# A masked-attention kernel on one core: VectorE's negative masks moved directly behind its positive masks

**Profiler page.** How to read it: one execution, slowest core, us unless ns; L and a number is a source line. 1 busy time by engine, 2 the same in 40 slices (tenths; PEclk the granted TensorE clock), 3 DMA queues, 4 the chain that set the end, 5 groups by cost and what they waited for, 6 DMA issues and landing times. The chain is left out here.

```text
span 2531.2 us, 87246 instructions
## 1 busy us (share of the span) xinstructions
PE 2425.5 (96%) x39896; PEld 2279.5 (90%) x39896; DVE 2298.7 (91%) x2225; ACT 2175.5 (86%) x2611; POOL 2.9 (0%) x18
## 2 busy tenths in 40 slices
PE   5899899999999999999999999999999999999996
PEld 2444499999999999999999989999999999999996
DVE  5676789999999999999999999999999999999997
ACT  1288899999988999988999889999889999899995
POOL 0000000000000000000000000000000000000000
PEclk9999899999999999999999999999999999999998
DMA  6678764544755546755546565456564455332210
GB/s 190 206 224 267 245 245 144 196 172 165 282 185 188 184 144 217 246 193 188 174 160 233 204 230 183 144 186 234 190 232 168 162 199 194 135 133 80 101 61 35
DMA packets 261058, 463.16 MB, mean 183 GB/s; under 512 B 14664, under 2 KB 186696, under 8 KB 242248
## 3 DMA queue, kind: packets, MB, share of 16 engines
q1 hardware_dynamic: 260688, 457.55, 52.8%
HBM read 387.71 MB, written 69.80 MB: 181 GB/s over the span
## 5 line engine op out<-in xcount | busy, mean ns | idle before, releaser
L1095 PE MATMUL ps<-shared 128*128 128x130 f16 x36864 | 2136.1, 220 | 49.0 <-DVE z L788 27.2
L1095 PEld LDWEIGHTS ps<-shared 128*128 128x128 fp8e4 x36864 | 2111.5, 98 | 56.7 <-issue 56.7
L477 ACT ACTIVATE shared<-z,n 128x1024 int8<-128x1024 f32 x864 | 915.3, 1137 | 12.6 <-PE ps L1095 10.5
L477 ACT ACTIVATE shared<-s1b,n 128x1024 int8<-128x1024 f32 x864 | 916.4, 1138 | 6.7 <-PE ps L1095 6.6
L744 DVE TENSOR_TENSOR shared<-shared,adjt 128x2048 int32<-128x2048 int32 x288 | 658.4, 2286 | 106.5 <-ACT shared L477 106.0
L752 DVE TENSOR_TENSOR shared<-shared,adjt 128x2048 int32<-128x2048 int32 x288 | 657.6, 2283 | 0.0
L732 DVE TENSOR_SCALAR shared<-s1b,sc 128x1024 int8<-128x1024 f32 x288 | 202.8, 746 | 4.5 <-PE ps L1095 4.5
L732 DVE TENSOR_SCALAR shared<-z,sc 128x1024 int8<-128x1024 f32 x288 | 202.8, 746 | 0.0
L640 DVE TENSOR_SCALAR adj_f<-adj_in 128x2048 uint8<-128x2048 int32 x144 | 175.6, 1220 | 14.5 <-PE ps L1004 13.9
L1068 PE MATMUL ps<-shared 128*128 128x512 f32 x384 | 168.8, 596 | 0.0
L473 ACT CAST z<-ps 128x512 int32<-128x512 f32 x120 | 69.3, 577 | 109.9 <-PE ps L1004 109.9
(11 more groups left out here) (104 smaller groups left out, 637.2 us busy)
## 6 DMA issues: line engine op xcount, KB each, us to landing
shared<-v_scratch SPq DMA_DIRECT2D x144, 1040.0 KB, 8.5
adj_in<-in_adj_dram SPq DMA_DIRECT2D x144, 1024.0 KB, 6.8
adjt_scratch<-z SPq DMA_DIRECT2D x120, 256.0 KB, 6.9
adjt<-adjt_scratch SPq DMA_DIRECT2D x30, 1024.0 KB, 9.0
v_scratch<-z SPq DMA_DIRECT2D x12, 1040.0 KB, 6.2
z<-in_x_dram SPq DMA_DIRECT2D x48, 256.0 KB, 2.8
s1b<-negs_scratch SPq DMA_DIRECT2D x24, 512.0 KB, 6.5
z<-negs_scratch SPq DMA_DIRECT2D x24, 512.0 KB, 6.7
```

The lines of the kernel that those rows point to most:

```text
L477: return act.activation(cmp_i8[s % 3][:, c * IB:(c + 1) * IB], s1b[n % 2], ACT.Sign, bias=n2[:, h, s * SEG + c:s * SEG + c + 1])
L1095: return pe.matmul(ps[:, r // PER_BANK, at:at + REG], m[:, c * IB + t * P:c * IB + (t + 1) * P], V[hp][:, s * SEG + c, sg], start=first, s ...
```

**Timings so far.**

- time, median of 3 runs: 2535.68 us (2534.48 to 2536.32)
- the profiled execution's own time: 2533.09 us
- its span: 2531.2 us
- granted TensorE clock, mean: 0.989 of full speed
- TensorE matmul busy: 2425.5 us (96%)
- VectorE busy: 2298.7 us (91%)
- ScalarE busy: 2175.5 us (86%)
- L744 AND, 288 times: 658.4 us, 2286 ns each
- L752 XOR, 288 times: 657.6 us, 2283 ns each
- L732 compare, 576 times: 405.6 us, 746 ns each

**Reference program.**

```python
h = jnp.einsum('ni,hif->hnf', x, W)                 # 8 heads, 512 -> 64
s1 = jnp.einsum('hnf,hf->hn', h, a1)
s2 = jnp.einsum('hnf,hf->hn', h, a2)
scores = leaky_relu(s1[:, :, None] + s2[:, None, :], negative_slope=0.2)
scores = jnp.where(adj[None] > 0, scores, NEG_BIG)  # adj: 6144 x 6144 of 0 and 1
att = softmax(scores, axis=-1)
out = elu(concat_heads(jnp.einsum('hnm,hmf->hnf', att, h)))
return layernorm(x + out)
```

**Change tried.** In VectorE's loop over segments, the call that makes the negative mask of segment s moves ahead of the call that compares VectorE's two tiles of segment s + 1. The operations and their waits are the same.

```diff
                         if s == 1 and n:
                             join(n - 1, 1)
+                        take_negative(n, s)
                         if n * NSEG + s + 1 < NHEADS * NSEG:
                             compare(n + (s + 1) // NSEG, (s + 1) % NSEG)
-                        take_negative(n, s)
                     if b < NB - 1 and s % 2 == 0:
                         cast_unit(UNITS + UPH * n + s // 2)
```

**Forecast.** The prediction took a loop through VectorE and ScalarE, about as long as TensorE's head, as the bound. Five pairs, 0.55 us a head less 0.1 us slack, over 39 heads gave 17.6 us: 2553 us, range 2540 to 2566.

**Effect.** Change in run time: +0.82%.

| | before | after |
|---|---|---|
| time, median | 2535.08 us (2534.33 to 2536.32, 4 runs) | 2555.89 us (2555.12 to 2556.6, 4 runs) |
| ratio to before | | 1.0082, 95% interval 1.0064 to 1.0099 |
| span of the profiled execution | 2531.2 us | 2553.6 us |
| granted TensorE clock, mean | 0.989 | 0.987 |

A forecast was written before the change was run, and what follows sets the result against it.

The forecast's parts named there:

- The size of one pair: On VectorE, an instruction right behind one it needs loses a 0.08 us overlap and gains a 0.03 us gap: about 0.11 us.
- The five pairs: In VectorE's part of the loop, five neighbours made dependent were to cost 0.55 us a head.
- Which pairs count: In the VectorE-ScalarE loop: AND to XOR in segments 4, 5, 0 and 2, and comparison to AND in segment 0.
- The slack of 0.1 us a head: In the loop, some 0.1 us of the 0.55 us a head was to find slack, leaving 0.45 us.
- How many heads pay: In the five blocks other than the last, about 39 heads were to pay 0.45 us each, 17.6 us.
- the first head of the last block: The last block, having no casts, was to have slack for all of the 0.55 us a head.
- The gain of the earlier mask: TensorE's waits for the negative mask: at most 6.2 us to gain, mostly turning into waiting for the join.

**Why the prediction was right, and which term was too small.**

**The main cause: neighbours on VectorE that depend on each other no longer overlap, and VectorE sits in a loop that sets the pace.** With the old order and two needless completion waits added at the same places, the kernel took 2557.95 us against 2536.46 for the kernel before, 21.5 us more; the change itself cost 20.8 us. With the new order and a negative mask that doesn't read the positive one, it took 2539.69 us. So the order is not the cause; the waiting for the neighbour's completion is. The loop runs from VectorE's AND of segment 4 to the next head's division, and from there over ScalarE back to the AND of segment 4. Its part on ScalarE took 7.60 us before and after; its part on VectorE went from 37.61 to 38.30 us, and a head from 45.21 to 45.90, the same 0.69 us.

**The size of one pair.** The prediction took 0.11 us, from an overlap of 0.08 us that goes and a gap of 0.03 us that comes. For AND to XOR that held: gaps of 0.03 to 0.04 us, so 0.12 us at most. For comparison to AND it was too small: the gap was 0.10 us, and the pair cost 0.19 us. This is the mis-sized term. The five pairs in a head's loop, four of 0.12 and one of 0.19 us, come to about 0.66 us instead of 0.55. With the negative mask made without the positive one, the gap behind the comparison was the only one left in the loop, and the heads in which VectorE had no slack grew by 0.21 us. The trace of before already held a larger dependent gap than the one that was used, 0.10 us between the two additions to the output (L820 and L823).

The traces show an overlap of 0.08 us between neighbours in VectorE's loop that don't wait for each other, and none between those that do. By the Trainium skill, Perfetto Trace Analysis, section Optimizing Scalar/DVE Operations, an instruction's fixed overhead is profiled at about twice its engine-busy part, since the half for the write acknowledgement overlaps with the next instruction. The trace agrees that there is an overlap, of 0.08 us.

Waits alone, with the same instructions in the same order, cost 21.5 us here. By the Trainium skill, VectorE: DVE Perf Modes, section The DRAIN you can't avoid, eight chained copies took the same time with a semaphore after each as with one after the last, so that it cost nothing extra there. In this kernel the measurement differs, and it decides.

**Which pairs count.** The prediction named the loop: from segment 4 VectorE works without a gap to the next head's division, the division releases ScalarE, and its comparisons release VectorE's segment 4. It counted the pairs of segments 4, 5, 0 and 2 and left out those of 1 and 3, and that was right. With the new order in segments 1 and 3 alone the kernel took 2537.64 us, which can't be told from the 2536.46 of before. In segment 3 the cost went into a wait for ScalarE, which shrank from 1.87 to 1.74 us.

**The slack of 0.1 us a head.** The prediction gave no row for this term; it came out at 0.14 us. In every second ordinary head of the kernel before, VectorE stood idle for 0.20 us in the loop, waiting for ScalarE, where it overlapped by 0.08 us in the others, so the loop was 0.28 us longer in those heads. After the change all took 45.90 us in the mean: the short ones grew by 0.70 us, the long ones by 0.39 in the mean, 0.55 together. The 0.04 us beyond the five pairs fit the 0.01 us by which an AND or XOR behind such a gap is longer (2.29 us in place of 2.28).

**How many heads pay.** The prediction had 39 heads of 0.45 us. In the traces 39 heads carry the loss, 19.9 us together, 0.51 us each: 29 ordinary ones by 0.55 us, the first heads of the second to fifth blocks by 0.5, the second heads of the first five blocks by 0.2, and the first head of the last block, which the prediction had taken as free, by 0.78. The lengths of the other eight changed by 0.3 us at most and cancel. In the last six heads, where VectorE has no casts, TensorE ran its last 4608 masked products in one piece of 262.36 us before and after.

**The gain of the earlier mask.** The prediction let it turn into waiting for the join. TensorE's wait for the XOR did fall, from 6.2 to 1.8 us in the view of waits, but its wait for the join rose from 27.2 to 58.8. The 6.2 us were not all that there was to gain, as the prediction had it: by the starts of its segments, added up over the run, TensorE began segment 5 9.3 us sooner behind segment 4, and the next segment 0 27.2 us later behind segment 5. At the end of the second block's first head, where VectorE is late by the layer norm's work, the waits were 1.41 us for the XOR and 4.11 for the join; after the change they were 0.45 and 5.56. The sum grew by 0.49 us, about as much as in an ordinary head. With the new order in segment 5 alone, where TensorE began that segment 10.5 us sooner in all, the kernel was 5.7 us slower.

The forecast of 2553 us was 2.9 us short. Of this 2.3 us are the 39 heads of 0.51 in place of 0.45 us. A pair of 0.19 in place of 0.11 us is the largest miss in that; the pairs of 0.12 in place of 0.11 add to it, and the larger slack takes some of it back. The other 0.6 us are less than the runs of one kernel differ by.

**What to carry to other kernels.**

Between two VectorE instructions of which the second needs the first, put an independent one, if VectorE is in the loop that sets the pace: here each such pair brought together cost 0.12 to 0.19 us, and it returns in every round. Ask of an earlier result who waits for it last: the mask came earlier by two comparisons, but TensorE's next start hung on the join further down the same list. An idle time of 0.15 us ahead of an engine that is 96% busy doesn't say that the other engines have room; look for the loop in which every wait is ended by another member of it, and compare its length with a round's: here both were 45.21 us before and 45.90 after.

**What the runs showed of the hardware that was not expected.**

The gap between dependent VectorE instructions isn't one number. It was 0.03 to 0.04 us from AND to XOR, from AND to comparison and from XOR to AND, but 0.10 us from the comparison to the AND and between the two additions to the same output tile. The chain of work of the kernel before shows what stands in the gap between the additions, where DVEq is VectorE's sequencer:

```profile
2246.77 0.61 DVE shared L820
2247.38 0.03 issue
2247.41 0.02 DVEq L822
2247.43 0.04 issue
2247.48 0.10 DVE shared L823
```

L822 is the second of two waits ahead of the addition, the one for the neighbour, and it stands in the trace as a semaphore instruction of its own. After the change the AND behind a comparison has such a record too: in all 39 gaps of 0.09 to 0.11 us a semaphore instruction of the AND's second or third wait (L739 or L743) ended 0.05 to 0.06 us after the comparison, and the AND began 0.05 us behind it. In the gaps of 0.03 to 0.04 us there is none; there the kernel's text has the wait for the neighbour as the first or only one. So the place of that wait among the waits of an instruction goes with the size of the gap. That it is the cause, and not the operation or the type of what it writes, no run shows: none exchanged the two waits.
